# One transformer layer at the end of a four-layer network: the attention's order of work and the two feed-forwards' order by halves

**Trace summary.** How to read it: one execution, slowest core, us unless ns; L and a number is a source line. 1 busy time by engine, 2 the same in 40 slices (tenths; PEclk the granted TensorE clock), 3 DMA queues, 4 the chain that set the end, 5 groups by cost and what they waited for, 6 DMA issues and landing times.

```text
span 449.0 us, 5477 instructions
## 1 busy us (share of the span) xinstructions
PE 372.7 (83%) x1877; PEld 198.2 (44%) x1877; DVE 315.4 (70%) x683; ACT 185.4 (41%) x306; POOL 184.2 (41%) x130
## 2 busy tenths in 40 slices
PE   2889994895787767877879999987898798878994
PEld 1468873541232223333355444454565383534441
DVE  3485623569999989899975249867566899476275
ACT  3466444468765557566611001351653403611101
POOL 4575961005899999689853000130553000100000
PEclk9989996697799999999995999998799999979998
DMA  8700000000000000000000000000000000000001
GB/s 335 305 1 1 2 2 1 0 0 0 2 0 0 0 0 0 0 0 1 0 1 0 0 1 1 0 1 0 0 2 1 0 1 1 1 0 1 0 1 23
DMA packets 1464, 7.76 MB, mean 17 GB/s; under 512 B 288, under 2 KB 672, under 8 KB 928
## 3 DMA queue, kind: packets, MB, share of 16 engines
q1 hardware_dynamic: 1440, 7.45, 4.2%
HBM read 7.19 MB, written 0.26 MB: 17 GB/s over the span
## 4 chain that ended last, share of the span: by engine, by line
PE 27%; DVE 22%; ACT 4%; POOL 3%; issue 3%; DVEq 0%; POOLq 0%
PE psum_b L1514 4%; PE psum_a L1653 3%; PE psum_b L1653 3%; DVE ln_stats L873 3%; DVE room L1224 3%; POOL room L341 2%; PE psum_a L1591 2%; DVE ln_aff L1105 2%; DVE ln_mv L876 2%; ACT room L689 2%; DVE ln_mid L1098 2%; PE psum_c L1602 2%; DVE room L1080 2%; PE psum_d L1669 2%; PE psum_c L1669 2%
## 5 line engine op out<-in xcount | busy, mean ns | idle before, releaser
L341 POOL TENSOR_TENSOR room<-room 128x1024 f32<-128x1024 f32 x31 | 72.9, 2357 | 10.8 <-PE psum_b L1514 6.9
L1514 PE MATMUL psum_b<-room,pack_g 128*128 128x512 f32 x120 | 57.0, 599 | 7.3 <-POOL room L341 7.3
L1514 PEld LDWEIGHTS psum_b<-room,pack_g 128*128 128x128 f32 x120 | 22.0, 190 | 29.9 <-issue 18.1
L570 ACT ACTIVATE room<-room,m_a 128x1020 f32<-128x1020 f32 x28 | 31.9, 1139 | 6.5 <-DVE room L982 4.4
L272 POOL TENSOR_TENSOR room<-room 128x768 f32<-128x768 f32 x8 | 21.5, 2712 | 13.9 <-ACT room L458 5.6
L788 DVE TENSOR_TENSOR room<-room 128x1536 f32<-128x1536 f32 x8 | 22.4, 2852 | 3.2 <-PE psum_b L1321 3.2
L1602 PE MATMUL psum_c<-pack_low 128*128 128x512 bf16 x86 | 23.7, 426 | 0.0
L584 ACT ACTIVATE room<-psum_c 128x1024 f32<-128x1024 f32 x18 | 18.4, 1023 | 12.1 <-PE psum_c L1493 10.9
L426 ACT ACTIVATE ln_ve<-ln_mv,pack_gx 128x4 f32<-128x4 f32 x20 | 5.9, 297 | 41.2 <-DVE ln_mv L876 41.2
L413 POOL TENSOR_TENSOR room<-room,c_r 128x1024 f32<-128x1024 f32 x8 | 15.2, 1894 | 18.9 <-DVE c_r L1189 18.9
L578 ACT ACTIVATE room<-psum_c 128x1024 f32<-128x1024 f32 x14 | 14.3, 1024 | 19.6 <-PE psum_c L1487 19.6
(11 more groups left out here) (373 smaller groups left out, 872.7 us busy)
## 6 DMA issues: line engine op xcount, KB each, us to landing
pack_gc<-in_gc SPq DMA_DIRECT2D x1, 1593.0 KB, 13.7
pack_gm<-in_gm SPq DMA_DIRECT2D x1, 1196.0 KB, 10.4
pack_gm<-in_gm SPq DMA_DIRECT2D x1, 1192.0 KB, 16.1
pack_g<-in_g SPq DMA_DIRECT2D x1, 1151.5 KB, 6.4
pack_g<-in_g SPq DMA_DIRECT2D x1, 1012.0 KB, 8.1
pack_gx<-in_gx SPq DMA_DIRECT2D x1, 640.5 KB, 3.5
out<-room SPq DMA_DIRECT2D x2, 128.0 KB, 2.4
pack_low<-in_low SPq DMA_DIRECT2D x1, 224.0 KB, 8.1
```

The lines of the kernel that those rows point to most:

```text
L341: pool.tensor_tensor(m_hc[:, k % 2], m_h[:, k % 2], m_cs[k], ALU.mult).then_inc(sem("m_hc"), 1)
L570: act.activation(m_da[:, d, k % 2].rearrange("p (b l) -> p b l", l=HW)[:, :, lo:hi], m_dt[:, d].rearrange("p (b l) -> p b l", l=HW)[:, :, ...
L1514: last = pe.matmul(PB[:, h * 512:(h + 1) * 512], ident, m_hc[:, slot, h * 512:(h + 1) * 512], start=first, stop=last_one, skip_group_check ...
```

**Old kernel.**

| | us |
|---|---|
| median of 3 runs | 449.6 (446.74 to 454.42) |
| the profiled execution | 450.94, its span 449.0 |
| busy: TensorE, VectorE, ScalarE, GpSimd | 372.7, 315.4, 185.4, 184.2 |

**Reference program.**

```python
def _ffn(x, ng, nb, w1, b1, w2, b2):
    h = _ln(x, ng, nb)
    h = _swish(h @ w1.T + b1)
    return h @ w2.T + b2

def _mhsa(x, a_ng, a_nb, qkv_w, qkv_b, rel_w, out_w, out_b):
    B, T, D = x.shape
    H, hd = rel_w.shape
    h = _ln(x, a_ng, a_nb)
    qkv = (h @ qkv_w.T + qkv_b).reshape(B, T, 3, H, hd)
    q = qkv[:, :, 0].transpose(0, 2, 1, 3)
    k = qkv[:, :, 1].transpose(0, 2, 1, 3)
    v = qkv[:, :, 2].transpose(0, 2, 1, 3)
    scores = jnp.einsum('bhqd,bhkd->bhqk', q, k) * hd ** (-0.5)
...
    attn = jax.nn.softmax(scores + bias[None], axis=-1)
    o = jnp.einsum('bhqk,bhkd->bhqd', attn, v).transpose(0, 2, 1, 3).reshape(B, T, D)
    return o @ out_w.T + out_b

def _forward(x, ...):
    x = x + 0.5 * _ffn(_ln(x, g_ffn1, b_ffn1), ...)
    x = x + _mhsa(_ln(x, g_mhsa, b_mhsa), ...)
    x = x + _conv(_ln(x, g_conv, b_conv), ...)
    x = _ln(x + 0.5 * _ffn(_ln(x, g_ffn2, b_ffn2), ...), g_out, b_out)
    return x
```

**Patch.** The scores of units 0 and 1 are issued before half 1's q, k and v, whose PSUM places change for it; VectorE takes the maxima of unit u before the reciprocal of unit u-1 and the copy of unit u-2. The last unit's multiplication is shared between GpSimd and ScalarE; half 0's attention sum and its moments go ahead of the last copy. The ten filler products after the first scores are gone. In both feed-forwards the second product of half 0 comes ahead of the first product of half 1, and the silu of half 0 ahead of half 1's eviction; the fillers are placed anew (14 in place of 2 ahead of the second feed-forward's half 1). The sum of a feed-forward's half 1 stands after the next stage's second moments in place of ahead of its affine step.

```diff
--- before.py
+++ after.py
@@ -410,7 +410,9 @@
 
                     for u in range(2 * B):
                         pool.wait_ge(sem("c_r"), u + 1)
-                        pool.tensor_tensor(c_p[:, u % 3], c_p[:, u % 3], c_r[:, u].unsqueeze(2).to_broadcast([P, 4, HW]), ALU.mult)\
+                        n = 4 if u < 2 * B - 1 else 2
+                        pool.tensor_tensor(c_p[:, u % 3, 0:n], c_p[:, u % 3, 0:n],
+                                           c_r[:, u, 0:n].unsqueeze(2).to_broadcast([P, n, HW]), ALU.mult)\
                             .then_inc(sem("c_p"), 1)
 
         @block.scalar
@@ -650,8 +652,9 @@
                     rstd(0, 1, True)
                 rstd(1, 1)
                 act.preload_act_table_set("silu_and_others")
-                turned(1, ACT.Identity, c_in, P, cst(f"c_{name}_ng"), cst(f"c_{name}_nb"))
-                for h in range(2):
+                for h in range(2):
+                    if h == 1:
+                        turned(1, ACT.Identity, c_in, P, cst(f"c_{name}_ng"), cst(f"c_{name}_nb"))
                     for f in range(2):
                         i = 2 * h + f
                         bias = cst("c_bias")[:, 2 * n + f:2 * n + f + 1]
@@ -690,6 +693,11 @@
                                    bias=c_nmax[:, u, k:k + 1], accum_out=c_sum[:, u, k:k + 1]).then_inc(sem("c_exp"), 1)
                 if u >= 4 and u % 2 == 0:
                     attended(u // 2 - 2)
+            act.wait_ge(sem("c_r"), 2 * B)
+            for k in range(2, 4):
+                last = act.activation(c_p[:, (2 * B - 1) % 3, k], c_p[:, (2 * B - 1) % 3, k], ACT.Identity,
+                                      scale=c_r[:, 2 * B - 1, k:k + 1])
+            last.then_inc(sem("c_p_high"), 1)
             attended(B - 2)
             attended(B - 1)
 
@@ -1105,10 +1113,10 @@
                     step(dve.scalar_tensor_tensor(ln_aff[:, t], ln_mid[:, t], ln_r[:, r, t:t + 1], cst(b), ALU.mult, ALU.add))
                 settle()
 
-            def pair(src, g, b, late, r=0):
-
-
-                moments(src, 0, 0)
+            def pair(src, g, b, late, r=0, begun=False):
+
+                if not begun:
+                    moments(src, 0, 0)
                 centre(src, 0, g)
                 late[0]()
                 affine(0, r, b)
@@ -1121,7 +1129,9 @@
                 moments(ln_aff, 1, 1)
                 normalise(ln_aff, 1, 1, twice=True)
 
-            def second_half(src, give):
+            def second_half(src, give, later=False):
+                if later:
+                    return (lambda: None), (lambda: (give(), moments(src, 0, 1))), (lambda: None)
                 return give, lambda: moments(src, 0, 1), lambda: None
 
             def chosen_half():
@@ -1155,24 +1165,7 @@
                                                     lambda: (chosen(0, 7), chosen_half())), r=2)
             feed_forward_sum(0, c_x[:, 0], 0)
 
-            pair(c_x[:, 0], "c_mhsa_g", "c_mhsa_b", second_half(c_x[:, 0], lambda: feed_forward_sum(0, c_x[:, 0], 1)))
-            dve.wait_ge(sem("c_q_place"), 1)
-            dve.wait_ge(sem("c_k_place"), 1)
-            for h in range(2):
-                for i in range(2):
-                    dst, src, scale, place = ((c_q, PB, 1.0, c_q_place), (c_k, PC, cst("k_scale"), c_k_place))[i]
-                    dve.wait_ge(sem("c_qk_psum"), 2 * h + i + 1)
-                    dve.scalar_tensor_tensor(dst[:, columns(h)].rearrange("p (b l) -> p b l", l=HW),
-                                             src[:, columns(h)].rearrange("p (b l) -> p b l", l=HW),
-                                             scale, place[:].unsqueeze(1).to_broadcast([P, 2, HW]), ALU.mult, ALU.add)\
-                       .then_inc(sem("c_qk"), 1)
-                for i in range(2):
-                    dve.wait_ge(sem("c_v_psum"), 2 * h + i + 1)
-                    src, col = ((PD, h * 512), (PC, (1 - h) * 512))[i]
-                    last = dve.tensor_tensor(c_v[:, HALF * h + i:HALF * h + HALF:2], src[:, col:col + 2 * P].rearrange("p (t c) -> p t c", t=2),
-                                             cst("c_v_b").unsqueeze(1).to_broadcast([P, 2, P]), ALU.add)
-                last.then_inc(sem("c_v"), 1)
-
+            pair(c_x[:, 0], "c_mhsa_g", "c_mhsa_b", second_half(c_x[:, 0], lambda: feed_forward_sum(0, c_x[:, 0], 1), later=True))
             def greatest(u):
                 dve.wait_ge(sem("c_scores"), u + 1)
                 dve.tensor_reduce(c_nmax[:, u], (PA, PB)[u % 2][:, :].rearrange("p (k j) -> p k j", k=4), AX.X, ALU.max,
@@ -1188,13 +1181,33 @@
                 dve.wait_ge(sem("c_exp"), 4 * u + 4)
                 dve.reciprocal(c_r[:, u], c_sum[:, u]).then_inc(sem("c_r"), 1)
 
-            for u in range(2 * B + 2):
-                if u < 2 * B:
-                    greatest(u)
-                if u >= 2:
-                    turned_probs(u - 2)
-                if u < 2 * B:
-                    parts_of_sum(u)
+            dve.wait_ge(sem("c_q_place"), 1)
+            dve.wait_ge(sem("c_k_place"), 1)
+            for h in range(2):
+                if h == 1:
+                    greatest(0)
+                    greatest(1)
+                for i in range(2):
+                    dst, scale, place = ((c_q, 1.0, c_q_place), (c_k, cst("k_scale"), c_k_place))[i]
+                    src = PC[:, i * 512:i * 512 + 512] if h else (PB, PC)[i][:, 0:512]
+                    if h == 1 and i == 1:
+                        parts_of_sum(0)
+                    dve.wait_ge(sem("c_qk_psum"), 2 * h + i + 1)
+                    dve.scalar_tensor_tensor(dst[:, columns(h)].rearrange("p (b l) -> p b l", l=HW),
+                                             src.rearrange("p (b l) -> p b l", l=HW),
+                                             scale, place[:].unsqueeze(1).to_broadcast([P, 2, HW]), ALU.mult, ALU.add)\
+                       .then_inc(sem("c_qk"), 1)
+                for i in range(2):
+                    dve.wait_ge(sem("c_v_psum"), 2 * h + i + 1)
+                    src, col = (PC if i == 1 and h == 0 else PD), (512 if i == 1 and h == 0 else i * 512)
+                    last = dve.tensor_tensor(c_v[:, HALF * h + i:HALF * h + HALF:2], src[:, col:col + 2 * P].rearrange("p (t c) -> p t c", t=2),
+                                             cst("c_v_b").unsqueeze(1).to_broadcast([P, 2, P]), ALU.add)
+                last.then_inc(sem("c_v"), 1)
+
+            for u in range(2, 2 * B):
+                greatest(u)
+                parts_of_sum(u - 1)
+                turned_probs(u - 2)
 
             def attention_sum(h):
                 dve.wait_ge(sem("c_att_psum"), h + 1)
@@ -1203,8 +1216,13 @@
                 residual_sum(dve.tensor_tensor(c_x[:, 1, half(h)], src, c_base[:, half(h)], ALU.add))
 
             attention_sum(0)
-
-            pair(c_x[:, 1], "c_conv_g", "c_conv_b", second_half(c_x[:, 1], lambda: attention_sum(1)))
+            parts_of_sum(2 * B - 1)
+            turned_probs(2 * B - 2)
+            moments(c_x[:, 1], 0, 0)
+            turned_probs(2 * B - 1)
+
+            pair(c_x[:, 1], "c_conv_g", "c_conv_b", (lambda: None, lambda: (attention_sum(1), moments(c_x[:, 1], 0, 1)),
+                                                     lambda: None), begun=True)
             dve.wait_ge(sem("cleared"), 4)
             margin = KC // 2
             for h in range(2):
@@ -1671,19 +1689,14 @@
                     last.then_inc(sem("e_y_psum"), 1)
 
             def feed_forward(n, name):
-                keep_busy(PA[:, 512:1024] if n == 0 else PC[:, 0:512], (12, 16)[n])
-                for h in range(2):
-                    other = PA[:, (1 - h) * 512:(1 - h) * 512 + 512]
-                    if h == 1:
-                        keep_busy(other, (18, 2)[n])
-                    turn_normed(h, P)
-                    keep_busy(other, 3)
+
+                def first(h):
                     turned_out()
                     for f in range(2):
                         pe.matmul((PB, PC)[f][:, columns(h)], cst(f"c_{name}_w1", C * f, C * f + C)[:, f * P:(f + 1) * P],
                                   c_in[C * f:C * f + C, columns(h)], start=True, stop=True).then_inc(sem("c_hid_psum"), 1)
-                keep_busy(PA[:, 0:512], 3)
-                for h in range(2):
+
+                def second(h):
                     pe.wait_ge(sem("c_hid"), 4 * n + 2 * h + 2)
                     for t in tiles(h):
                         col = h * 512 + t % HALF * C
@@ -1692,6 +1705,18 @@
                                              cst(f"c_{name}_w2")[:, f * C:(f + 1) * C], start=(f == 0), stop=(f == 1))
                     last.then_inc(sem("c_ff_psum"), 1)
 
+                keep_busy(PA[:, 512:1024] if n == 0 else PC[:, 0:512], (12, 16)[n])
+                turn_normed(0, P)
+                keep_busy(PA[:, 512:1024], 3)
+                first(0)
+                keep_busy(PA[:, 0:512], (18, 14)[n])
+                turn_normed(1, P)
```

(87 more changed lines are left out.)

**Effect.** New time over old: 0.9931, so faster.

The changed kernel takes 447.9 us (median; 444.1 to 453.8) against 450.0 us for the kernel before on the same chips (446.7 to 454.4). The ratio is 0.9931, with a 95% interval of 0.9906 to 0.9955: about 3.1 us faster (0.0069 x 450.0), less than the forecast 4 us and inside the forecast range. The quotient of the medians is a little nearer to 1 because the ratio leaves out each kernel's slow runs, more than 1.5% above its fastest. The profiled execution took 446.12 us, its span is 444.2 us.

The account below looks back on a forecast made before the run. Serial chains between engines were taken to set the time, with the matrix engine bounding the changed attention loop. Terms -6.5 + 2 + 0.5 + 1.2 gave -2.8 us, moved to -4: forecast 445.6 us, range 441 to 450.5.

Parts of the forecast that it names:

- Earlier first maxima: Attention: scores 0 and 1 skip half 1's q and k, ten fillers go; first maxima some 3 us earlier, less 0.5.
- Seven loop steps 2.3 us shorter: Attention loop: maxima stop waiting for the unit before's exponentials; steps fall from 3.40 us to the matrix engine's 3.07 us round.
- 2 us taken off for the clock: Attention loop: matrix engine now bounds it, so time at the lower clock is paid in full; 2 us off the gain.
- way to 454 us: Strongest opposite case: without the ten fillers the clock stays low for some 20 us of the loop, giving 454 us.
- Tail: End of attention: split last multiplication and half 0's statistics taken before the last projection save about 1.5 us.
- First feed-forward 0.5 us longer: First feed-forward: half 1's sum moves out of a filled wait onto the path, costing 0.5 us.
- the 1.5 us forecast: Feed-forwards: half 0's sum starts about 1.5 us earlier, its second product not awaiting half 1's first; expected to be given back.
- Second feed-forward 1.2 us longer: Second feed-forward: twelve more fillers start half 1's turn about 1.8 us late; slack takes a part, leaving 1.2 us cost.
- The attention's terms: Attention: loop steps 2.3 us, first maxima some 3 us less 0.5, tail about 1.5 us; given together as -6.5 us.
- the step from -2.8 to -4: Whole kernel: summed terms gave -2.8 us, moved to -4 because some clock loss was taken as already in the old loop.

**Why the prediction was nearly right in the sum and wrong in a term.**

The main cause of the gain: the scores of units 0 and 1 no longer stand behind half 1's q, k and v. From the normalised half 0 to the first maxima it took 11.73 us before and 8.19 after, 3.54 us less, while the whole kernel gained 3.1 us (ratio 0.9931, 0.9906 to 0.9955). With those scores alone put back behind q, k and v the kernel took 449.7 us, ratio 1.006 (1.001 to 1.011): nothing of the gain was left, and the attention took 2.97 us more in the trace.

- **Earlier first maxima, forecast about 3 us: right.** 3.54 us. Moving the scores makes 2.54 of them by the run that put them back; 1.0 us goes with q and k of half 1, which ran at the lower clock before (1.19 us a product, 309.19) and at the full one in that run. Whether every execution of the kernel before has that low stretch is open, as there is one trace of it.

- **Seven loop steps 2.3 us shorter, because maxima no longer wait for the exponentials and TensorE's round of 3.07 us would bound: this is the step that failed.** From the first maxima to the last it took 23.81 us before (313.23 to 337.04) and 23.42 after (308.48 to 331.90), 0.39 less; from the last maxima to the last projection it took 9.35 before and 9.72 after, so 0.37 of that went again. From the first transposes of probabilities to the last projection (called the loop below) it is 27.73 us before and 27.70 after. Part of the error is in the reading of before: the 3.40 us a step hold one step of 4.01 (323.13 to 327.14), in which the maxima waited for TensorE, late from the lower clock; the others took 3.29 to 3.32. The rest is a wait that the forecast did not look for. Maxima of unit u now stand ahead of the reciprocal of unit u-1 in VectorE's list, so the multiplication and the transposes of that unit start later. In the timeline of the changed kernel, unit 3:

```profile
320.92 0.21 ACT L692 ACTIVATION_READ_ACCUMULATOR room<-psum_b,c_nmax 128x1 f32 x1
...
322.30 1.23 DVE L1171 TENSOR_REDUCE c_nmax<-psum_a 128x4 f32<-128x1024 f32 x1 [1.25 <-PE psum_a L1738]
...
323.44 0.17 DVE L1182 RECIPROCAL c_r<-c_sum 128x4 f32<-128x4 f32 x1
...
323.69 1.89 POOL L414 TENSOR_TENSOR room<-room,c_r 128x1024 f32<-128x1024 f32 x1 [2.47 <-DVE c_r L1182]
...
325.63 0.86 PEld L1777 LDWEIGHTS psum_c<-pack_g,room 128*128 128x128 f32 x8 [0.71 <-POOL room L414]
```

The sums of unit 3 were there at 321.13, but the reciprocal came at 323.44, behind the maxima of unit 4, which VectorE had itself waited 1.25 us for; the multiplication ended at 325.58, and TensorE stood idle for it for 0.31 us. Its rounds, from scores to scores, were 3.07 to 3.08 us before (scores at 329.04, 332.12, 335.19) and 3.07, 3.45 and 3.08 us after (scores at 321.12, 324.19, 327.64, 330.72). In the kernel before, the reciprocal of a unit ran 0.04 us after its exponentials' sums and the maxima after it (330.37 and 330.46):

```profile
330.12 0.21 ACT L689 ACTIVATION_READ_ACCUMULATOR room<-psum_a,c_nmax 128x1 f32 x1
...
330.37 0.18 DVE L1189 RECIPROCAL c_r<-c_sum 128x4 f32<-128x4 f32 x1 [0.87 <-ACT room L689]
330.46 1.19 DVE L1178 TENSOR_REDUCE c_nmax<-psum_b 128x4 f32<-128x1024 f32 x1
```

The wait moved from the exponentials to the reciprocal. Behind the last maxima it costs most: the reciprocal of unit 6, whose sums were there at 332.02, comes at 333.04, its copy ends at 337.59, and the transposes of the last unit, which write where that copy reads, start at 337.69:

```profile
333.04 0.17 DVE L1182 RECIPROCAL c_r<-c_sum 128x4 f32<-128x4 f32 x1
...
336.37 1.22 DVE L1178 COPY room<-psum_c 128x1024 f32<-128x1024 f32 x1 [0.41 <-PE psum_c L1777]
...
337.69 1.06 PE L1777 MATMUL psum_c<-pack_g,room 128*128 128x128 f32 x8 [0.38 <-issue]
```

With VectorE's old order alone put back the last maxima came 0.35 us later and the last projection 0.90 us sooner after them (8.82 us in place of 9.72), so the loop took 27.15 us, 0.55 less than the changed kernel's. With TensorE kept at the full clock by fillers the seven steps took 21.57 us in the old order and 20.76 in the new one, the way behind them 8.82 and 9.72, and the loop 24.96 and 25.05 us: what the new order gains over seven steps it gives back behind them. In the kernel before, TensorE also ran its list without a wait from 318.66 to 338.33, while it was still behind from the lower clock, so quicker maxima had little to give there.

- **2 us taken off for the clock: 0 in the comparison.** The forecast let the lower level eat into a shorter loop. In truth the loop had one such stretch before (about 319 to 326; granted clock 0.52 from 320.4 on) and has one as long after (314 to 320.4, 0.50), so it cancels. The forecast's way to 454 us, some 20 us at the lower level once the ten fillers are gone, did not come either. What the level costs was measured otherwise, and is near the 2 us: 27.70 us of loop against 25.05 with fillers in TensorE's gaps, 2.65 us that the changed kernel leaves lying. The two levels are 1.2 and 2.4 GHz; the Trainium skill, "TensorE: Matmul & The Clock Gate", section "What's actually happening", says that the gate sets the level by how busy TensorE has lately been. The traces bear that out only in part: the clock stayed at 1.00 in both traces with fillers in the gaps, but also in one with the gaps unfilled, that of the kernel with the feed-forwards put back.

- **Tail (last multiplication shared, moments of half 0 early) 1.5 us shorter: half of it at most.** From the last projection to the convolution's first normalised half it took 4.35 us before and 3.61 after, 0.74 less; counted from the last maxima, it is 13.70 and 13.33, 0.37 less. The shared multiplication is 0.85 us shorter (1.89 before, 1.04 after), but the last transposes then wait for the copy shown above, so it brings little. The moments of half 0 are done early (337.51), but the root stands on ScalarE behind the eviction of the last product with v (341.18), which itself waits for the last copy; so VectorE's affine step starts at 342.02, and not before.

- **First feed-forward 0.5 us longer, for half 1's sum moved onto the path: right.** Measured 0.51, and 0.01 with the feed-forwards put back. Counted from half 1's normalisation, half 0's sum starts at 5.84 us in place of 6.03, so hardly earlier and not by the 1.5 us forecast: it waited for GpSimd's base (ended 293.98), not for the product. The affine step, the scaling after the root, starts at 8.83 us in place of 8.78, because its root comes behind half 1's silu and a table load:

```profile
294.52 0.68 ACT L662 ACTIVATE room<-psum_c,pack_gc 128x512 f32<-128x512 f32 x1
...
295.21 1.28 ACT L673 ACT_TABLE_LOAD   x1
...
296.51 0.30 ACT L428 ACTIVATE ln_ve<-ln_mv,pack_gx 128x4 f32<-128x4 f32 x1
296.84 0.20 ACT L431 ACTIVATE ln_r<-ln_ve 128x4 f32<-128x4 f32 x1
...
297.08 0.87 DVE L1113 SCALAR_TENSOR_TENSOR ln_aff<-ln_mid,ln_r,pack_gc 128x64 f32<-128x64 f32 x4 [0.60 <-ACT ln_r L431]
```

  The cost itself lies behind it: with half 1's sum moved there, from the affine step to the attention's first normalised half it is 3.21 us (297.08 to 300.29) in place of 2.75 (298.75 to 301.50).

  The Trainium skill, "ScalarE: Activation LUTs", section "What ACT_TABLE_LOAD costs", gives about 1283 ns for such a load whatever the set; this trace agrees, with 1.28 us. The section adds about 1380 ns for a drain; here the root starts 0.02 us after the load (296.51), so no such drain shows.

- **Second feed-forward 1.2 us longer, for twelve more fillers ahead of half 1's turn: the mechanism held in part, the size was half.** Measured 0.63, and gone with the feed-forwards put back. Half 1's turn came 1.93 us after its normalisation began (379.09 to 381.02), where it had been 0.40 us (384.60 to 385.00), so the fillers delayed it by 1.53 us and not 1.8. Half 0's sum did start 1.07 us earlier (4.95 us after half 1's normalisation in place of 6.02), but the affine step, which waits for the root behind silu and table load, started 0.63 us later (9.15 in place of 8.52): that is the whole cost. The first feed-forward has the same new order and no more fillers than before, and there the affine step starts 8.83 us after half 1's normalisation; by that, an estimate, 0.31 us of the 0.63 are the new order's and 0.32 the fillers'. No run tried it.

Sum of what was measured: -3.54 for the way to the first maxima, -0.39 for the seven steps, -0.37 from the last maxima to the convolution's norm, +0.51 and +0.63 for the feed-forwards: -3.16 us. The forecast's own terms, 3 + 2.3 + 1.5 less 2 + 0.5 + 1.2, make -3.1, which is as near as it is by luck: 3.0 us too much for the steps and the tail stood against 2 us of clock loss that did not come, 0.5 too little for the first maxima and 0.6 too much for the second feed-forward. The attention's terms are written as -6.5 where they add up to -6.8, or -6.3 with the first feed-forward's 0.5 taken off, which the sum then counts once more; and the step from -2.8 to -4 is a judgement with no row behind it.

**What to carry to other kernels.**

When an engine's list is reordered so that one wait goes, look at what the moved instruction now stands ahead of: here the maxima left the exponentials' way and entered the reciprocal's, and what seven steps gained (0.4 us) was lost behind the last maxima. Look at each step of a loop ahead of taking a mean: one of seven here was a step at the lower clock. Expect gain from what shortens the way into the loop, 3.5 us here. Skewing two halves pays only where the next consumer's own wait ends earlier; here it hung on a root behind a silu and a table load, and the skew cost 1.1 us.

**What the runs showed of the hardware.**

The same attention code took 25.02 us in the loop with the granted clock at 1.00 and 27.70 us with about 6.5 us at 0.50, with the same gaps of TensorE from the attention's first normalised half on. The two kernels differ in the first feed-forward ahead of it, and whether that or the chance of the execution set the clock is open. Executions of one kernel differ too: the changed kernel had spans of 442.2 to 442.3 us at a mean granted clock of 0.943, 443.4 to 444.4 at 0.938 and 446.0 to 446.3 at 0.931. So stages must be compared with their granted clocks beside them. The part ahead of the change differed by 1.72 us between the traces of before and after, more than half of the whole gain.
